# Respacing the attention passes and the segment search over the conv tiles, a shorter conv sort, and LayerNorm closings at other sort steps, in a one-layer graph network kernel

## Chip, cores and metric

One core of a Trainium2 chip runs the whole layer in one launch. The metric is the device time in microseconds of one execution. Engines are named as in the profile: PE is TensorE (PEld its weight loads), DVE is VectorE, ACT is ScalarE, POOL is GpSimd, SP issues plain DMAs.

## What is computed

The input `x` has 6250 nodes of 256 numbers; (`src`, `dst`) are 100,000 edges, and a second edge list of 131,072 is cut by clipping to the same nodes.

```
xn = layernorm(x)
x  = x + relu(xn @ w0 + segment_sum((xn @ w1)[dst], src))     # conv
       + linear_attention(xn)                                 # q, k = elu(.) + 1; context = k^T v; 8 heads
x  = x + mixture(layernorm(x))     # graph attention (GAT) scores choose 2 of 4 experts per node
```

The conv sums the message rows of a node's neighbours; the graph attention takes a segment maximum, a segment sum of exponentials and a weighted sum over the second edge list; then each node gets two of four expert MLPs (256 to 512 to 256, GELU).

## The kernel before

The nodes lie in 49 blocks of 128 (`NB`). The kernel is written with one instruction stream per engine, and the order of work is laid out by hand: each loop on each engine has the same index, and `if k == ...` says after which tile of a group an operation is issued. Semaphores order the engines; each engine runs its own list in order, so an instruction that waits holds up everything behind it on that engine.

**Stage 1, about 0 to 286 us.** DVE sorts the conv edge keys (target and source in one number, 128 x 1024) with a bitonic network, `sort_keys`: 55 stages inside the rows (`order_pairs`, two operations of 128x512 each, L616 and L617; `step` counts the yields), and then, for q = 1 to 7, a turned part: the keys are copied with a sign (L650), PE transposes them into PSUM (`turn_keys`, L1493), ACT evicts half of them (`evict_turn`, L1238), DVE orders the turned halves (L633, L634) and some stages more, writes L663 and L664, all is turned back, and six stages follow. `c_srt.out` and `c_srt.turned` count these hand-overs. Meanwhile ACT makes LayerNorm sums (49 blocks) and, once DVE has given it `nmean` (L684), the squares (49 blocks, L1252). DVE closes them: variance (L687), then reciprocal (L690) and `nbias` (L691) behind ACT's square root (L1260). These closings are put between sort steps 32, 48 and 50. With `norm_ready`, ACT normalises blocks (L1266), PE transposes and projects them (`block_a`, L1480), ACT evicts, and SP stores x_n, the messages and own terms (L412 to L416). The first 14 blocks (`EARLY_BLOCKS`) go ahead of the first turn on PE and on ACT, and three blocks between two turns after it. Behind the last sort stage PE transposes the keys once more (L1526), and DVE derives from them the gather indices `cidx` (L709), the low bits of the targets, the block of every tile (through `last_i`, `last_f` and eight matmuls, L1531), and `same`; then it signals `conv_sorted` (L717).

**Stage 2, the loop over conv tiles, about 286 to 1466 us.** 104 groups (`GROUPS`) of 8 tiles (`G`); a tile is 128 sorted edges of one block of targets. `g` is the group, `k` the tile in it (a "slot"). POOL gathers 128 message rows per tile (L558) into a ring of 16 (`ROWS_RING`) and waits with tile n for PE's tile n - 16. PE multiplies them with a one-hot matrix (L1541) into one of three banks (`BANKS`) and waits with tile n for DVE's tile n - 3. DVE makes the one-hots of a group (`conv_onehots`, L720), adds each tile to the running sum (`conv_add`, L731), and ACT copies it away (`keep_run`, L1322). Between these lie, in the same loop,
- the sort of the GAT keys, at slots 1, 4, 7 (`SORT_AT`), until about group 58, with its turns three tiles later;
- pass 1 of the attention (groups 0 to 48): `project_k`, `project_v`, `context` on PE, `exps_b`, `evict_v` on ACT, `elu` (L739, L744) and `add_bias` (L749) on DVE;
- pass 2 (from group 51, `PASS2`): `project_q` (8 matmuls L1480), `exps_b`, `elu`, `attend` (L1587), `normalisers` and `scale_heads` (L765 to L770), `transpose_att` (L1475), `evict_att` (L1316), `project_att` (4 matmuls L1480), `add_attention` (L782). `project_q(u)` waits for `add_attention(u-2)`, `project_att(u-1)` for `evict_att(u-1)` and `elu(NB+u)`;
- the segment search (from group 61, `SEARCH_AT`), a block every 6 tiles: `find_rows` on DVE (L817, L818), `select_rows` on PE (L1604, L1608), `count_rows` on DVE (L826).

**Stage 3, about 1466 us to the end.** Second LayerNorm, target terms scattered by POOL, then experts on PE beside the GAT sums on DVE with POOL's gathers of GAT rows (about 1500 to 2640), and the merge. The change touches none of this.

The functions that the diff touches:

Of the kernel before, what the change touches and what calls it, by code (L numbers as in the profile page):

```python
# [166 lines left out]
def layer(nc, io):  # L167
    ctx = ExitStack()
    with ctx:
# [155 lines left out]
        g_srt = Sort(*g_sort, sem("gat_keys_out"), sem("gat_keys_turned"), sem("gat_keys_half"))  # L325
        last_ready, last_spread, conv_sorted = sem("last_ready"), sem("last_spread"), sem("conv_sorted")
# [188 lines left out]
        def _(pool):  # L515
# [48 lines left out]
            pool.wait_ge(conv_sorted, 1)  # L564
# [28 lines left out]
        def _(dve):  # L593
# [42 lines left out]
            def sort_keys(srt):  # L636
# [10 lines left out]
                for q in range(1, QD + 1):  # L647
# [16 lines left out]
                    V.tensor_tensor(to_hi, lo_, hi_, ALU.max).then_inc(srt.out, 1)  # L664
                    yield
# [15 lines left out]
            for step, _ in enumerate(sort_keys(c_srt)):  # L681
                if step == 32:
                    dve.wait_ge(a_stats, NB)
                    V.tensor_scalar(nmean[:], sums[:], -1 / D, None, ALU.mult).then_inc(mean_ready, 1)  # L684
                if step == 48:
                    dve.wait_ge(a_stats, 2 * NB)
                    V.tensor_scalar(ssq[:], ssq[:], 1 / D, EPS, ALU.mult, ALU.add).then_inc(var_ready, 1)  # L687
                if step == 50:
                    dve.wait_ge(std_ready, 1)
                    do(V.reciprocal(rstd[:], std[:]))  # L690
                    V.tensor_tensor(nbias[:], nmean[:], rstd[:], ALU.mult).then_inc(norm_ready, 1)  # L691

            final = c_srt.buffer(SORT_STAGES)
            V.memset(signal_word[:], 0.0).then_inc(c_srt.out, 1)
            last8 = final.bitcast(I32).rearrange("p (k l) -> p k l", l=P)[:, :, P - 1]
            do(V.tensor_scalar(last_i, last8, SRC_BITS + 7, 63, ALU.logical_shift_right, ALU.bitwise_and))
            V.tensor_scalar(last_f, last_i, float(NB - 1), None, ALU.min).then_inc(last_ready, 1)

# [8 lines left out]
            dve.wait_ge(c_srt.turned, 4 * QD + 1)  # L707
            keys_t = in_tile_order(ps[:, 6:8, :].bitcast(I32))
            do(V.tensor_scalar(tiled(cidx), keys_t, IDS, None, ALU.bitwise_and))  # L709
# [159 lines left out]
            for g in range(GROUPS):  # L869
                for k in range(G):  # L870
                    n = g * G + k
                    conv_add(n)
                    if k == 0 and g + 1 < GROUPS:
                        conv_onehots(g + 1)
# [8 lines left out]
                    if g == PASS2 - 1 and k == 2:  # L883
                        finish_context()
                        attention_columns()
# [3 lines left out]
                    if k == 1 and 0 <= u - 1 < NB:  # L889
                        normalisers(u - 1)  # L890
                        scale_heads(u - 1)
                    if k == 5 and 0 <= u < NB:
# [3 lines left out]
                    if g >= SEARCH_AT:  # L896
                        i = (g - SEARCH_AT) * G + k
                        b, at = divmod(i, SEARCH_EVERY)
                        if at == 1 and b < NB:
                            find_rows(b)  # L900
# [329 lines left out]
        def _(act):  # L1230
# [63 lines left out]
            for i in range(2 * QD):  # L1294
                evict_turn(c_srt, i)
# [30 lines left out]
            for g in range(GROUPS):  # L1326
# [4 lines left out]
                for k in range(G):  # L1331
# [4 lines left out]
                    if g < NB:  # L1336
                        if k == 3:
                            exps_b(g)
                        if k == 5:
                            evict_v(g)  # L1340
                    u = g - PASS2
                    if k == 3 and 0 <= u < NB:
# [126 lines left out]
        def _(pe):  # L1469
# [53 lines left out]
            final = c_srt.buffer(SORT_STAGES)  # L1523
            pe.wait_ge(c_srt.out, 4 * QD + 1)
            for k in range(W // P):
                ins = T(ps[:, 6 + k // 4, k % 4 * P:(k % 4 + 1) * P], final[:, k * P:(k + 1) * P], ident[:])  # L1526
            ins.then_inc(c_srt.turned, 1)
# [91 lines left out]
            for g in range(GROUPS):  # L1619
                for k in range(G):  # L1620
# [4 lines left out]
                    if g < NB:  # L1625
                        if k == 1:
                            project_k(g)
                        if k == 3:
                            project_v(g)
                    if k == 0 and 0 <= g - 1 < NB:  # L1630
                        context(g - 1)
                    u = g - PASS2
                    if k == 1 and 0 <= u < NB:
                        project_q(u)
                    if k == 3 and 0 <= u - 1 < NB:
                        transpose_att(u - 1)
                    if k == 6 and 0 <= u - 1 < NB:
                        project_att(u - 1)
                    if k == 7 and 0 <= u < NB:
                        attend(u)  # L1640
# [154 lines left out]
```

## Time and profile before

| | us |
|---|---|
| median of three runs (lowest to highest) | 2758.33 (2757.13 to 2760.40) |
| the profiled execution's own time | 2759.71 |
| its span, first to last instruction | 2757.5 |
| DVE busy | 2151.3 (78%) |
| PE busy | 2169.0 (79%) |
| POOL busy | 1777.1 (64%) |
| ACT busy | 933.3 (34%) |

Times below are microseconds from the span's start; durations of one instruction are in ns where the row says so. Busy shares are averages over stages with different limits, so a stage has to be read by itself: which engine never waits there, and which wait ends last. A row's idle time is that of the engine just before the instruction, with what released it.

### The profile page before, as it was taken

The page shows a single profiled execution, that of the slowest core. Times are in us where ns is not written, and L with a number is a line of the kernel's source. Part 1 is how long each engine was busy: PE and PEld are TensorE (multiplying, and loading weights), DVE is VectorE, ACT ScalarE, POOL GpSimd, SP SyncE. Part 2 cuts the span into 40 slices and gives each one's busy share as a digit, 9 for nine tenths or more (in the row PEclk, how much of TensorE's full clock was granted, in tenths as well). Part 3 has the DMA queues.
Part 4 walks back from the last instruction along what each step waited for, and adds up shares of the span by engine and source line. Part 5 has one row for each costly group of instructions (what it writes and reads, how often), then busy time and mean ns, then how long its engine had stood idle before and what let it go on. Part 6 is the DMA issues. An engine that isn't in the chain of part 4 may idle for free.

```text
span 2757.5 us, 35848 instructions
## 1 busy us (share of the span) xinstructions
PE 2169.0 (79%) x10545; PEld 1649.3 (60%) x10545; DVE 2151.3 (78%) x4492; ACT 933.3 (34%) x2608; POOL 1777.1 (64%) x1751
## 2 busy tenths in 40 slices
PE   0674777777777666666666999999999999999458
PEld 0332455545544544544455988888888888888356
DVE  8588787777877777777778368888888888888684
ACT  4641233333333333333335422222222222222155
POOL 0000677777777776766673777777777777777560
PEclk9986787899897899999996799999999999999669
DMA  5331233333333333333335111222222222111434
GB/s 176 117 112 57 82 106 104 105 105 107 102 105 105 107 108 104 106 104 106 104 100 187 21 41 46 47 54 47 46 47 67 46 47 46 24 24 24 129 118 167
DMA packets 148063, 237.70 MB, mean 86 GB/s; under 512 B 43240, under 2 KB 107740, under 8 KB 147616
## 3 DMA queue, kind: packets, MB, share of 16 engines
q0 software_dynamic: 68192, 119.51, 18.3%
q1 hardware_dynamic: 79680, 115.90, 12.2%
q8 instruction: 88, 1.44, 0.2%
q14 instruction: 103, 0.84, 0.1%
HBM read 174.80 MB, written 60.45 MB: 85 GB/s over the span
## 4 chain that ended last, share of the span: by engine, by line
POOL 37%; PE 19%; DVE 17%; issue 16%; DMA 7%; ACT 3%; ACTq 1%; DVEq 0%; POOLq 0%
POOL work L558 35%; PE ps L1541 6%; DMA work<-messages,work 6%; PE ps L1480 6%; DVE work L731 4%; DVE acc L616 3%; DVE acc L617 2%; POOL first_target_terms L575 2%; PE ps L1758 2%; ACT acc L1322 1%; PE ps L1493 1%; PE ps L1608 1%; ACT acc L1252 1%; PE ps L1741 1%; DVE x_sb L782 1%
## 5 line engine op out<-in xcount | busy, mean ns | idle before, releaser
L558 POOL DMA_INDIRECT work<-messages,work x832 | 883.0, 1061 | 570.4 <-DVE signal_word L717 277.6
L558 POOL DMA_INDIRECT work<-gat_rows,work x784 | 784.9, 1001 | 238.9 <-issue 238.9
L1541 PE MATMUL ps<-work 128*128 128x256 f32 x1664 | 555.8, 438 | 157.2 <-DMA work<-messages,work 113.9
L1322 ACT ACTIVATE acc<-work 128x256 f32 x832 | 346.6, 417 | 792.8 <-DVE work L731 732.7
L731 DVE SCALAR_TENSOR_TENSOR work<-work,ps 128x256 f32<-128x256 f32 x831 | 396.1, 477 | 252.3 <-PE ps L1541 226.3
L1541 PEld LDWEIGHTS ps<-work 128*128 128x128 f32 x1664 | 308.5, 210 | 317.3 <-DMA work<-messages,work 210.6
L1386 ACT ACTIVATE work<-ps,b_col 128x128 f32<-128x128 f32 x784 | 224.1, 369 | 738.9 <-PE ps L1480 738.5
L1480 PEld LDWEIGHTS ps<-acc,work 128*128 128x128 f32 x3136 | 382.6, 193 | 51.2
L1480 PE MATMUL ps<-acc,work 128*128 128x128 f32 x3136 | 383.4, 276 | 0.0
L1686 PE MATMUL ps<-work 128*128 128x256 f32 x1568 | 371.0, 379 | 0.7 <-ACT work L1386 0.7
L1711 PE MATMUL ps<-hrow,work 128*128 128x400 f32 x960 | 357.4, 500 | 0.5 <-DVE work L1032 0.5
L1480 PE MATMUL ps<-work 128*128 128x256 f32 (+1 forms) x980 | 233.1, 372 | 143.9 <-DVE x_sb L782 75.2
L1686 PEld LDWEIGHTS ps<-work 128*128 128x128 f32 x1568 | 283.0, 190 | 31.4 <-ACT work L1386 0.9
L1480 PEld LDWEIGHTS ps<-work 128*128 128x128 f32 x980 | 172.6, 209 | 201.7 <-issue 93.3
L1032 DVE TENSOR_TENSOR work<-ps,work 128x400 f32<-128x400 f32 x480 | 259.6, 561 | 21.7 <-PE ps L1711 11.8
L1040 DVE TENSOR_REDUCE work<-work 128x16 f32<-128x784 f32 x240 | 232.8, 970 | 8.3
L1711 PEld LDWEIGHTS ps<-hrow,work 128*128 128x128 f32 x960 | 172.5, 190 | 82.6 <-DVE work L1032 3.5
L950 DVE TENSOR_TENSOR work<-ps,work 128x256 f32<-128x256 f32 x148 | 62.6, 423 | 108.6 <-PE ps L1686 107.2
L720 DVE TENSOR_TENSOR work<-iota_h,work 128x1024 f32<-128x1024 f16 x104 | 127.3, 1224 | 0.0
L1480 PE MATMUL ps<-acc 128*128 128x512 f32 x196 | 99.9, 636 | 0.0
L1005 DVE TENSOR_TENSOR_SCAN work<-work 128x64 f32<-128x64 f32 x320 | 94.3, 366 | 2.1
L616 DVE TENSOR_TENSOR acc<-acc 128x512 f32<-128x512 f32 x132 | 91.3, 692 | 4.6
(293 smaller groups left out, 2395.0 us busy)
## 6 DMA issues: line engine op xcount, KB each, us to landing
experts_out<-work SPq DMA_DIRECT2D x37, 512.0 KB, 2.7
work<-experts_out SPq DMA_DIRECT2D x37, 512.0 KB, 6.2
work<-messages,work POOLq DMA_INDIRECT x832, 2.8
work<-x_n_t SPq DMA_DIRECT2D x98, 128.0 KB
work<-gat_rows,work POOLq DMA_INDIRECT x784
running_sums<-work SPq DMA_DIRECT2D x16, 768.0 KB, 4.6
x_n_t<-acc SPq DMA_DIRECT2D x49, 128.0 KB, 1.8
messages<-acc SPq DMA_DIRECT2D x49, 128.0 KB, 1.7
```

Of the source, the lines that this page charges most:

```text
L558: gp.indirect_dma_start(out=dest, out_offset=None, in_=table, in_offset=bass.IndirectOffsetOnAxis(ap=column, axis=0)).then_inc(arrived, 16)
L616: st.did(V.tensor_tensor(to_lo, lo_, hi_[:, :, ::-1] if mirrored else hi_, ALU.min))
L720: V.tensor_tensor(oh[g % 2].rearrange("p (a b) -> p a b", b=P), iota_h[:].rearrange("p (a b) -> p a b", a=1).broadcast_to((P, G, P)), dlo[ ...
L731: V.scalar_tensor_tensor(run[n % R_RING], run[(n - 1) % R_RING], same[:, n:n + 1], ps[:, 5 + n % BANKS, 0:D], ALU.mult, ALU.add).then_inc( ...
L1032: ins = V.tensor_tensor(picked3[:, :, a:b], ps[:, 4 + (2 * n + h) % 3, 0:(b - a) * HW].rearrange("p (t r) -> p r t", r=HW), hi_mask[:, i * ...
L1040: do(V.tensor_reduce(R[c % R_BUFS][:, at:at + HW], picked3, AX.X, ALU.add))
L1322: A(acc[:, bass.ds(at, D)], run[n % R_RING], ACT.Copy).then_inc(conv_kept, 1)
L1386: ins = A(hT[n % 2][:, c * P:(c + 1) * P], ps[:, n % 2, c * P:(c + 1) * P], ACT.Gelu, bias=b1_col[:, e * FC + c:e * FC + c + 1])
L1480: ins = M(out, left[c], right[c], start=(c == 0), stop=(c == C - 1))
L1541: M(ps[:, 5 + n % BANKS, 0:D], oh[n // G % 2][:, n % G * P:(n % G + 1) * P], rows[n % ROWS_RING], start=True, stop=True).then_inc(conv_psu ...
L1686: ins = M(ps[:, 2 + n % 2, 0:D], hT[n % 2][:, f * P:(f + 1) * P], w2[:, (e * FC + f) * D:(e * FC + f + 1) * D], start=(f == 0), stop=(f == ...
L1711: M(ps[:, 4 + (2 * n + h) % 3, 0:(b - a) * HW], made_oh[n // 2 % 2][:, n % 2 * P:(n % 2 + 1) * P], hrow3[:, a:b, 0:HW], start=True, stop=T ...
```

## The change

Five edits. (1) The DVE closings of the first LayerNorm move from sort steps 32, 48 and 50 to 15, 36 and 38. (2) The conv sort stops ahead of its last turned step (`return` in `sort_keys` for the conv keys at q = 7): each group of 128 keys is then complete but not ordered within itself. Turned as they lie, the keys have each tile on the 128 partitions, so the last stages, ACT's last eviction and the eight final transposes go; the largest key of each tile comes from a maximum over the turned keys in PSUM. (3) A new semaphore `sources_ready` lets POOL's gathers go as soon as `cidx` is there; PE and ACT still wait for `conv_sorted`. (4) The operations of both attention passes and the one-hots sit behind other tiles of a group, on PE, ACT and DVE. (5) `find_rows` is issued for the next block of the search, behind the tile `at == 3`, not behind tile `at == 1` for its own.

```diff
--- before.py
+++ after.py
@@ -323,6 +323,7 @@
         dve_step = sem("dve_step")
         c_srt = Sort(*c_sort, sem("conv_keys_out"), sem("conv_keys_turned"), sem("conv_keys_half"))
         g_srt = Sort(*g_sort, sem("gat_keys_out"), sem("gat_keys_turned"), sem("gat_keys_half"))
+        sources_ready = sem("sources_ready")
         last_ready, last_spread, conv_sorted = sem("last_ready"), sem("last_spread"), sem("conv_sorted")
         a_stats, mean_ready, var_ready, std_ready, norm_ready = (sem(n) for n in (
             "a_stats", "mean_ready", "var_ready", "std_ready", "norm_ready"))
@@ -561,7 +562,7 @@
 
             for k in range(4):
                 pool.wait_ge(a_stored[k], 48 * ((NB + 3 - k) // 4))
-            pool.wait_ge(conv_sorted, 1)
+            pool.wait_ge(sources_ready, 1)
             for n in range(CONV_NT):
                 if n >= ROWS_RING:
                     pool.wait_ge(conv_psum, n - ROWS_RING + 1)
@@ -662,6 +663,8 @@
                     st.settle()
                     V.tensor_tensor(to_lo, lo_, hi_, ALU.min).then_inc(srt.out, 1)
                     V.tensor_tensor(to_hi, lo_, hi_, ALU.max).then_inc(srt.out, 1)
+                    if q == QD and srt is c_srt:
+                        return
                     yield
                     yield
                     order_turned(srt, srt.buffer(stage), P // 2, 2 * q, True)
@@ -679,23 +682,18 @@
             do(V.tensor_copy(ident_h[:], ident[:]))
             build_keys(c_srt, conv_edges_in, 16 * 6, PAD_SOURCE)
             for step, _ in enumerate(sort_keys(c_srt)):
-                if step == 32:
+                if step == 15:
                     dve.wait_ge(a_stats, NB)
                     V.tensor_scalar(nmean[:], sums[:], -1 / D, None, ALU.mult).then_inc(mean_ready, 1)
-                if step == 48:
+                if step == 36:
                     dve.wait_ge(a_stats, 2 * NB)
                     V.tensor_scalar(ssq[:], ssq[:], 1 / D, EPS, ALU.mult, ALU.add).then_inc(var_ready, 1)
-                if step == 50:
+                if step == 38:
                     dve.wait_ge(std_ready, 1)
                     do(V.reciprocal(rstd[:], std[:]))
                     V.tensor_tensor(nbias[:], nmean[:], rstd[:], ALU.mult).then_inc(norm_ready, 1)
 
-            final = c_srt.buffer(SORT_STAGES)
-            V.memset(signal_word[:], 0.0).then_inc(c_srt.out, 1)
-            last8 = final.bitcast(I32).rearrange("p (k l) -> p k l", l=P)[:, :, P - 1]
-            do(V.tensor_scalar(last_i, last8, SRC_BITS + 7, 63, ALU.logical_shift_right, ALU.bitwise_and))
-            V.tensor_scalar(last_f, last_i, float(NB - 1), None, ALU.min).then_inc(last_ready, 1)
-
+            keys = c_srt.buffer(TURNS[-1][1])
             kb = W // P // 2
 
             def in_tile_order(ap):
@@ -704,9 +702,14 @@
             def tiled(ap):
                 return ap.rearrange("q (p k) -> q p k", k=W // P)
 
-            dve.wait_ge(c_srt.turned, 4 * QD + 1)
-            keys_t = in_tile_order(ps[:, 6:8, :].bitcast(I32))
-            do(V.tensor_scalar(tiled(cidx), keys_t, IDS, None, ALU.bitwise_and))
+            dve.wait_ge(c_srt.out, 4 * QD)
+            keys_t = keys.bitcast(I32).rearrange("q (k p) -> q p k", p=P)[:, 0:CONV_NT // (W // P)]
+            V.tensor_scalar(tiled(cidx), keys_t, IDS, None, ALU.bitwise_and).then_inc(sources_ready, 1)
+            dve.wait_ge(c_srt.turned, 4 * QD)
+            do(V.tensor_reduce(last_f.rearrange("p (j b) -> p b j", b=2),
+                               ps[:, 0:2, :].rearrange("p b (j x) -> p b j x", x=P), AX.X, ALU.max))
+            do(V.tensor_scalar(last_i, last_f.bitcast(I32), SRC_BITS + 7, 63, ALU.logical_shift_right, ALU.bitwise_and))
+            V.tensor_scalar(last_f, last_i, float(NB - 1), None, ALU.min).then_inc(last_ready, 1)
             do(V.tensor_scalar(tiled(low_i), keys_t, SRC_BITS, P - 1, ALU.logical_shift_right, ALU.bitwise_and))
             do(V.tensor_copy(dlo, low_i))
             dve.wait_ge(last_spread, 1)
@@ -870,7 +873,7 @@
                 for k in range(G):
                     n = g * G + k
                     conv_add(n)
-                    if k == 0 and g + 1 < GROUPS:
+                    if k == 3 and g + 1 < GROUPS:
                         conv_onehots(g + 1)
                     if k in SORT_AT:
                         next(sorting, None)
@@ -880,24 +883,26 @@
                         if g < XG:
                             dve.wait_ge(bp_in, 16)
                         add_bias(g // XG)
-                    if g == PASS2 - 1 and k == 2:
+                    if g == PASS2 - 1 and k == 5:
                         finish_context()
                         attention_columns()
                     u = g - PASS2
                     if k == 0 and 0 <= u - 2 < NB:
                         add_attention(u - 2)
-                    if k == 1 and 0 <= u - 1 < NB:
+                    if k == 2 and 0 <= u - 1 < NB:
                         normalisers(u - 1)
                         scale_heads(u - 1)
-                    if k == 5 and 0 <= u < NB:
+                    if k == 6 and 0 <= u < NB:
                         elu(NB + u)
                     if SEARCH_AT - 2 <= g < SEARCH_AT and k in (0, 2, 5):
                         next(deriving, None)
                     if g >= SEARCH_AT:
                         i = (g - SEARCH_AT) * G + k
                         b, at = divmod(i, SEARCH_EVERY)
-                        if at == 1 and b < NB:
-                            find_rows(b)
+                        if i == 0:
+                            find_rows(0)
+                        if at == 3 and b + 1 < NB:
+                            find_rows(b + 1)
                         if at == 4 and b < NB:
                             count_rows(b, 0)
                         if at == 5 and b < NB:
@@ -1292,7 +1297,8 @@
             for t in range(EARLY_BLOCKS):
                 block_a(t)
             for i in range(2 * QD):
-                evict_turn(c_srt, i)
+                if i + 1 < 2 * QD:
+                    evict_turn(c_srt, i)
                 for t in range(EARLY_BLOCKS + i * PER_TURN, min(EARLY_BLOCKS + (i + 1) * PER_TURN, NB)):
                     block_a(t)
 
@@ -1334,12 +1340,12 @@
                     if n in turn_at:
                         evict_turn(g_srt, turn_at[n])
                     if g < NB:
-                        if k == 3:
+                        if k == 4:
                             exps_b(g)
-                        if k == 5:
+                        if k == 7:
                             evict_v(g)
                     u = g - PASS2
-                    if k == 3 and 0 <= u < NB:
+                    if k == 4 and 0 <= u < NB:
                         exps_b(NB + u)
                     if k == 5 and 0 <= u - 1 < NB:
                         evict_att(u - 1)
@@ -1520,11 +1526,6 @@
                 turn_keys(c_srt, i)
                 for t in range(EARLY_BLOCKS + i * PER_TURN, min(EARLY_BLOCKS + (i + 1) * PER_TURN, NB)):
                     block_a(t)
-            final = c_srt.buffer(SORT_STAGES)
-            pe.wait_ge(c_srt.out, 4 * QD + 1)
-            for k in range(W // P):
-                ins = T(ps[:, 6 + k // 4, k % 4 * P:(k % 4 + 1) * P], final[:, k * P:(k + 1) * P], ident[:])
-            ins.then_inc(c_srt.turned, 1)
             pe.wait_ge(last_ready, 1)
             pe.wait_ge(a_w_ready, NB)
             for k in range(W // P):
@@ -1623,21 +1624,21 @@
                     if n in turn_at:
                         turn_keys(g_srt, turn_at[n])
                     if g < NB:
-                        if k == 1:
+                        if k == 2:
                             project_k(g)
-                        if k == 3:
+                        if k == 5:
                             project_v(g)
-                    if k == 0 and 0 <= g - 1 < NB:
+                    if k == 3 and 0 <= g - 1 < NB:
                         context(g - 1)
                     u = g - PASS2
-                    if k == 1 and 0 <= u < NB:
+                    if k == 0 and 0 <= u - 1 < NB:
+                        attend(u - 1)
+                    if k == 2 and 0 <= u < NB:
                         project_q(u)
-                    if k == 3 and 0 <= u - 1 < NB:
+                    if k == 4 and 0 <= u - 1 < NB:
                         transpose_att(u - 1)
-                    if k == 6 and 0 <= u - 1 < NB:
+                    if k == 7 and 0 <= u - 1 < NB:
                         project_att(u - 1)
-                    if k == 7 and 0 <= u < NB:
-                        attend(u)
                     if g >= SEARCH_AT:
                         b, at = divmod((g - SEARCH_AT) * G + k, SEARCH_EVERY)
                         if at == 2 and b < NB:
```

## Rows read from the trace of the kernel before

**Rows 1.** Windows, all engines: the edge loop and the stage behind it.
```profile
286.00:1466.00 1180.00, 848.82 (x3491) 589.15 (x3491) 915.76 (x2047) 406.68 (x1055) 881.78 (x831) 0.90 0.37 104
...
1500.00:2640.00 1140.00, 1095.07 (x6239) 907.40 (x6238) 918.62 (x1841) 329.95 (x972) 857.80 (x853) 0.95 0.21 47
```
(Columns: window, length, busy time and count of PE, PEld, DVE, ACT, POOL; PE clock, DMA share, GB/s.)

**Rows 2.** The page's chain of waits, by line.
```profile
POOL work L558 35%; PE ps L1541 6%; DMA work<-messages,work 6%; PE ps L1480 6%; DVE work L731 4%; DVE acc L616 3%; DVE acc L617 2%; POOL first_target_terms L575 2%; PE ps L1758 2%; ACT acc L1322 1%; PE ps L1493 1%; PE ps L1608 1%; ACT acc L
```

**Rows 3.** Gathers L558 alone: windows (length, POOL busy, count), then the line's durations.
```profile
284.00:866.00 582.00, 457.06 (x409) 0.85 0.37 104
866.00:975.00 109.00, 84.93 (x80) 0.84 0.37 106
975.00:1461.00 486.00, 341.05 (x345) 0.98 0.37 104
...
L558 POOL DMA_INDIRECT work<-messages,work x345: 940/946/1978, 974.8 to 1459.5; - x173
```

**Rows 4.** POOL's waits, 284 to 866 and then 975 to 1461 (total us, times, longest).
```profile
POOL work L558 <- issue: 81.1, 266, 0.3
POOL work L558 <- PE ps L1541: 43.3, 142, 0.3
...
POOL work L558 <- PE ps L1541: 91.0, 170, 1.8
POOL work L558 <- issue: 53.7, 175, 0.7
```

**Rows 5.** Timeline of DVE, 56 to 117 us: closings and first turned step.
```profile
56.98 0.18 DVE L684 TENSOR_SCALAR nmean<-sums 128x49 f32<-128x49 f32 x1
...
81.42 0.19 DVE L687 TENSOR_SCALAR ssq<-ssq 128x49 f32<-128x49 f32 x1 [3.12 <-ACT acc L1252]
...
84.05 0.46 DVE L690 RECIPROCAL rstd<-std 128x49 f32<-128x49 f32 x1
...
116.25 0.69 DVE L633 TENSOR_TENSOR acc<-ps,acc 128x512 f32<-128x512 f32 x1 [25.39 <-ACT acc L1238]
```

**Rows 6.** Timeline of ACT: last sum, square root, first eviction for the sort.
```profile
30.97 0.19 ACT L1252 ACTIVATION_READ_ACCUMULATOR acc<-x_sb 128x1 f32 x1
...
81.40 1.28 ACT L1260 ACT_TABLE_LOAD   x1
82.69 0.25 ACT L1260 ACTIVATE std<-ssq 128x49 f32<-128x49 f32 x1
...
115.38 0.76 ACT L1238 ACTIVATE acc<-ps 128x256 f32<-128x256 f32 x2
```

**Rows 7.** Timelines of SP, DVE and POOL around the sort's end.
```profile
242.97 0.44 SPq L416 DMA_DIRECT2D own_terms<-acc  x1
...
262.95 0.68 DVE L664 TENSOR_TENSOR acc<-acc 128x512 f32<-128x512 f32 x1
...
277.02 1.02 DVE L709 TENSOR_SCALAR work<-ps 128x832 int32<-128x832 int32 x1 [1.77 <-PE ps L1526]
...
284.61 1.26 POOL L558 DMA_INDIRECT work<-messages,work  x1 [277.63 <-DVE signal_word L717]
```

**Rows 8.** Timeline, 1109 us: a gather beside the one-hots.
```profile
1109.08 1.22 DVE L720 TENSOR_TENSOR work<-iota_h,work 128x1024 f32<-128x1024 f16 x1
1109.18 1.93 POOL L558 DMA_INDIRECT work<-messages,work  x1 [0.30 <-issue]
```

**Rows 9.** Waits of all engines, 975 to 1433 us.
```profile
DVE work L731 <- PE ps L1541: 85.7, 103, 2.8
...
PE ps L1480 <- DVE x_sb L782: 61.0, 40, 2.0
PE ps L1480 <- ACT work L1316: 51.1, 40, 1.7
...
PE ps L1604 <- DVE work L818: 23.6, 37, 1.4
```

**Rows 10.** Groups of DVE instructions, 975 to 1433 us: the one-hots.
```profile
L720 DVE TENSOR_TENSOR work<-iota_h,work 128x1024 f32<-128x1024 f16 x40 | 49.5, 1236 | 0.0
```

## Prediction

> **What bounds the kernel now.** I read the profile by stages first, then the chain of waits, then one line closely. [rows 1] The edge loop (about 286 to 1466 us) is 43% of the span; the expert stage after it has TensorE busy in 1095 of 1140 us and is touched by no edit, so I let it move as a block. [rows 2] The chain of waits names GpSimd's gathers (L558) first, with 35% (both gather stages together), so in the edge loop I look at GpSimd and not at the busier VectorE.
>
> [rows 3, 4] give the loop in three stretches, all rows of L558. A gather takes at least 0.945 us (its median in the third stretch) and 0.305 lies before the next one: 1.25 us per tile is GpSimd's floor. In the first stretch (pass 1, 409 gathers) the mean gather is 457.06/409 = 1.118 us, and the idle time besides the 277.6 us before the first one is 81.1 + 43.3 = 124.4 us, or 0.304 each: GpSimd never waits for anybody, it is the bound, and what it loses is stretch, 0.173 us per gather. The second stretch is the same (84.93/80 = 1.062 us). In the third (345 gathers, segment search) the stretch is only 0.044 us, but idle is 91.0 + 53.7 = 144.7 us, 40 more than 345 x 0.304: here the ring of 16 rows is full and GpSimd waits for TensorE's tiles. The period there is 486/345 = 1.409 us.
>
> **Part 1, LayerNorm closings.** [rows 5] DVE reaches step 32 at 56.98 and step 48 at 81.42 - 3.12 = 78.30 us, so a sort stage takes 1.33 us, and at step 48 it waits 3.12 us for the squares. [rows 6] The sums are ready at 31.16. Step 15 is 17 stages ahead of step 32: 56.98 - 17 x 1.32 = 34.5, so the mean there waits for nothing (3.3 us of cover). The squares (24.2 us from nmean to the square root's table load at 81.40) then end at 58.9. Step 36 is four stages past step 32, at about 62.3: no wait either. The square root (1.5 us: 81.40 to 82.94) fits in the two stages (2.6 us) to step 38. That step comes 12 stages ahead of step 50 and without the 3.12 us: 84.05 - 15.9 - 3.12 = 65.0. ScalarE's normalising starts 19.0 us earlier. What gates the sort next is its first transpose, which TensorE and ScalarE reach only after 14 LayerNorm blocks: [rows 5, 6] DVE idles 25.39 us until the eviction at 115.38. From step 50 the sort has four stages and a copy of 0.9 us to do, about 90.9, so it is now ready at 87.7, and the eviction comes at 96.3: the idle time shrinks to 9.5 us and does not vanish. **Gain 19.0 us**, bounds 16 (if the square root's table load is late) and 19.2.
>
> **Part 2, the end of the conv sort.** [rows 7] Call X the end of the last L664, 263.63. Now follow a transpose, an eviction, one turned step and six stages, eight more transposes, and then the column work; gathers start on `conv_sorted`, at 284.61 = X + 21.0. After the change the first thing is the source indices, one operation on 832 elements (1.02 us from PSUM now), and GpSimd waits for that alone: first gather at X + 2.0. The stores it also waits for are issued by 243.4 and land well before X; both move together. **19.0 us earlier.** Removed besides: 14 DVE instructions and one ScalarE eviction pair. Added: a maximum over 1024 PSUM columns (1.26 us, by L709's rate) and two tiny operations, which now lie beside the first gathers, as does the column work up to `conv_sorted` (about X + 10.5). TensorE's first tile comes near X + 12, when seven gathers are out; the ring holds 16, so GpSimd is not stopped. More DVE work lies over the first gathers (index casts, `same`); I give 1.2 us back. Parts 1 and 2: 36.8 us.
>
> **Part 3, spacing in the loop.** No instruction is added; what changes is how many tiles lie between an operation on one engine and its partner on another. TensorE can be at most three tiles ahead of DVE (three banks), so a partner two or three slots behind costs it little, one slot a real wait. [rows 9] In the search stretch, 40 groups, TensorE waits 61.0 us for add_attention (project_q one slot behind it, and the one-hots in front), 51.1 for evict_att (project_att one slot behind) and 23.6 for find_rows (search matmul one slot behind); DVE idles 85.7 us on TensorE, 2.1 a group. The change makes these distances two, two and five, and moves the one-hots from slot 0 to 3. One distance stays short: project_att (slot 7) also waits for elu (now slot 6, was 5 with project_att in 6), so it still waits for DVE. Price: removing the first and third takes about 1.2 us of DVE's idle per group, leaving a loop near 10.2 (if elu costs nothing) to 10.9 us a group, against 11.3 now.
>
> GpSimd then becomes the bound again: 1.25 us plus stretch. [rows 8] shows what stretch is: the one-hots (two SBUF inputs) run from 1109.08 to 1110.30, and a gather that began at 1109.18 took 1.93 us, 0.81 past their end; if it begins in front of them it takes 0.95. One such operation of 1.24 us per group [rows 10], met at random, costs 1.24 x 1.24 / 2 = 0.77 us per group, 0.095 per gather at most; the third stretch now shows 0.044, the second (sorts in it too) 0.117. I take 0.08, between them, so 1.33 us per tile; with the TensorE and DVE loop's 10.2 to 10.9 us beside it I write 1.34. **Gain (1.409 - 1.34) x 345 = 24 us**, bounds -8 (the new waits cost more than the old) and 40 (all of the wait gone, no more stretch). The second stretch hides behind GpSimd: TensorE falls back in it and the ring takes that up.
>
> In pass 1 the spacing is priced at 0. GpSimd covers every wait there, and the order of long DVE operations is only turned round: sorts stay at slots 1, 4, 7, the one-hots lie between 3 and 4 instead of 0 and 1, with a sort right behind them in both. If that cover goes, the pass is bound by DVE. Bounds +15 and -15 us (a fifth of the 71 us of stretch).
>
> The Trainium skill (SBUF — State Buffer, Who interferes with whom) says that the port pair shared by DVE and GpSimd is an exclusive lock, held for a whole instruction by whoever issued first. By that rule (the stretched gather agrees) a gather that is no longer held back by TensorE meets more of these locks; if it met the one-hots each time, part 3 would give 8 us and not 24.
>
> **Sum.** 19.0 + 17.8 + 24 = 60.8 us off the profiled execution's 2759.7 (span 2757.5 and 2.2 around it): 2698.9. The median of the runs is 1.4 below that execution, so 2697.
>
> **Rivals.**
> A, the search stays gated (0.18): the elu wait of project_att, which is still one slot, sets the period. For it: 51.1 us of waits stand there now. Against it: the larger wait, 61.0, is at another place. Gain in part 3 about 5: 2716.
> B, each group's one-hots meet a gather (0.06): period 1.25 + 0.985/8 + 0.01 = 1.383, gain 9: 2712.
> C, the closings give nothing (0.04), as the change would then not do what it says: the early statistics are late, DVE waits at step 15. Against it, 3.3 us of cover. 2716.
> D, pass 1 loses stretch too (0.05), since the burst sort, one-hots, sort is followed by free slots: 20 more, 2677.
> E, slower (0.06): lock resonance in pass 1. If each group's three sort pairs and one-hots all begin just in front of a gather, stretch is 0.985 + 3 x 0.69 (the length of a sort operation, [rows 7]) = 3.06 us per group and not 1.38: 86 us over 51 groups, against 37 from parts 1 and 2 and 9 from part 3: 2798. It decides from a mean gather of about 1.15 us over the loop (now 883/832 = 1.061): 77 us of gain and waits over 832. Against it: gathers and DVE drift against each other now, and slots keep their order.
> My forecast has 0.61.
>
> **How the numbers follow.** The time is the forecast's. The range, 2674 to 2724, holds its bounds but the outermost, A to D at their points, and leaves out E and the far ends of part 3. A difference of 0.2% (5.5 us) is about what this measurement can tell from none. Faster by more: forecast and A to D, 0.94; E's lower edge gives 0.01 within; slower 0.05.
>
> **What would show it.** Part 1: nmean near 34.5, nbias near 65.5, the DVE wait before the first turned step 9 to 10 us. Part 2: first gather 2 us behind the last L664, near 246.6. Part 3: in the search, GpSimd's idle time per gather back at 0.305 (forecast), or above it with TensorE waiting at project_att (A); stretch 0.08 (forecast) or over 0.13 (B); in pass 1 still 0.17 with no wait (E if over 0.3). The expert stage should keep its length; if it changes by over 5 us, the block shift was wrong.

## The result and the profile after

The changed kernel takes 2707.7 us (median of four runs, 2705.2 to 2711.0) beside 2757.7 for the kernel before; the ratio is 0.9824, 95% interval 0.9811 to 0.9836, so 48.5 us (45 to 52) are gone and not the 60.8 of the sum. (The two medians lie 50.0 us apart; gains below all go by the ratios.) Its profiled execution has a span of 2709.2 us, 48.3 less. Its lines from 323 on are shifted by up to six: L559 is the gather, L707 the source indices, L734 the running sum, L747 elu's second half, L1486 the projections, L1542 the tile's matmul.

The closings and the first turned step, in the timeline of DVE, against [rows 5]:
```profile
34.43 0.18 DVE L687 TENSOR_SCALAR nmean<-sums 128x49 f32<-128x49 f32 x1
...
62.33 0.18 DVE L690 TENSOR_SCALAR ssq<-ssq 128x49 f32<-128x49 f32 x1
...
64.99 0.46 DVE L693 RECIPROCAL rstd<-std 128x49 f32<-128x49 f32 x1
...
97.97 0.69 DVE L634 TENSOR_TENSOR acc<-ps,acc 128x512 f32<-128x512 f32 x1 [10.23 <-ACT acc L1243]
```
No closing waits (no bracket), and the wait in front of the first turned step is 10.23 us, not 25.39. The step is 18.3 us earlier. The end of the sort, timelines of DVE and then of GpSimd, against [rows 7]:
```profile
245.32 0.89 DVE L707 TENSOR_SCALAR work<-acc 128x832 int32<-128x832 int32 x1
246.74 1.23 DVE L709 TENSOR_REDUCE acc<-ps 128x8 f32<-128x1024 f32 x1 [0.54 <-PE ps L1499]
...
247.11 1.16 POOL L559 DMA_INDIRECT work<-messages,work  x1 [240.14 <-DVE work L707]
```
The first gather comes at 247.11 (246.6 was forecast), 37.5 us earlier. So the edge loop had its lead; what became of it is in the gathers alone (window, length, POOL busy, count), against [rows 3]:
```profile
246.00:826.00 580.00, 454.56 (x409) 0.86 0.36 104
826.00:938.00 112.00, 87.63 (x81) 0.82 0.36 105
938.00:1414.00 476.00, 340.88 (x344) 0.90 0.37 106
```
The stretch per gather (busy time by count, less the 0.945 us of an undisturbed one) is 0.166, 0.137 and 0.046 us. The first stretch is 3 us shorter than before from its first gather on, the second one is 2 us longer, the third takes 8.5 us less for the same gathers, where 24 were forecast. GpSimd's waits in it, against [rows 4]:
```profile
POOL work L559 <- issue: 75.9, 249, 0.3
POOL work L559 <- PE ps L1542: 59.2, 95, 2.7
```
135.1 us less 344 x 0.304 leaves 30 us of waiting, where 40 stood before and none was forecast. The waits of all engines, 945 to 1390 us (40 groups), against [rows 9], say for what:
```profile
DVE work L734 <- PE ps L1542: 77.8, 61, 2.7
...
PE ps L1486 <- DVE work L747: 68.8, 40, 4.2
```
The three waits of PE before (61.0 for add_attention, 51.1 for evict_att, 23.6 for find_rows) are gone from the list, and one has come, for elu, 1.7 us per group and up to 4.2: project_att is in slot 7, elu in slot 6. Two smaller ones grew or came: 28.7 us for the running sum (L734; 5.5 before) and 11.5 for scale_heads (L773). All of PE's waits listed are 109 us, where 141 stood before. DVE's own idle time fell from 85.7 to 77.8 us only. One such place in the timeline:
```profile
1194.58 0.42 DVE L747 SCALAR_TENSOR_TENSOR work<-ps,work 128x256 f32<-128x256 f32 x1
1194.73 0.95 POOL L559 DMA_INDIRECT work<-messages,work  x1 [0.30 <-issue]
1194.92 0.47 DVE L734 SCALAR_TENSOR_TENSOR work<-work,ps 128x256 f32<-128x256 f32 x1
1195.15 2.04 PE L1486 MATMUL ps<-work 128*128 128x256 f32 x4 [2.25 <-DVE work L747]
...
1196.99 1.06 PE L1542 MATMUL ps<-work 128*128 128x256 f32 x2
...
1198.09 0.48 DVE L734 SCALAR_TENSOR_TENSOR work<-work,ps 128x256 f32<-128x256 f32 x1 [2.69 <-PE ps L1542]
...
1198.32 0.94 POOL L559 DMA_INDIRECT work<-messages,work  x1 [1.39 <-PE ps L1542]
```
It is read downwards: TensorE stands 2.25 us until elu's end, then runs project_att and the next tile; DVE has meanwhile used up its tiles and idles 2.69 us; the ring is full, and GpSimd waits 1.39 us. These matmuls ran at the lower clock (granted 0.50 from 1195.0 to 1198.2 us, that is 1.2 GHz): 2.04 us for the four of project_att and 1.06 for a tile, where other groups show 1.10 and 0.59. By these rows about 1.4 us (an estimate) of this one delay are the clock's. The pattern repeats every three groups: the wait for elu is about 1.2, 1.6 and 2.25 us, and the four matmuls take 1.10, 1.10 and about 2.05. The window 1030 to 1300 us of the kernel before, and then of the changed one (columns as in [rows 1]):
```profile
1030.00:1300.00 270.00, 186.62 (x964) 133.62 (x965) 211.90 (x571) 92.52 (x239) 187.43 (x191) 1.00 0.37 105
```
```profile
1030.00:1300.00 270.00, 204.87 (x978) 150.41 (x977) 215.28 (x576) 91.21 (x240) 189.96 (x193) 0.91 0.37 106
```
The mean granted clock of this stretch fell from 1.00 to 0.91, in an engine whose waits over the 40 groups are now fewer and longer (93 of 1.17 us on average, the longest 4.2; before, 131 of 1.08, the longest 2.0). The expert stage is unchanged (1094.6 us of PE busy in 1140, window 1452 to 2592, against 1095.1), so the block behind the loop moved as a block.

### The profile page after: what moved, and what is told of

It is laid out like the page before. It is cut to its first block, busy times and chain, and to the rows that moved or that the text cites. A ratio compares the mean times of both kernels' runs of the same rounds, so it can differ in the third digit from the quotient of the medians.

```text
span 2709.2 us, 35815 instructions
## 1 busy us (share of the span) xinstructions
PE 2187.2 (81%) x10537; PEld 1664.7 (61%) x10537; DVE 2142.6 (79%) x4478; ACT 928.5 (34%) x2606; POOL 1776.6 (66%) x1751
## 4 chain that ended last, share of the span: by engine, by line
POOL 39%; PE 20%; DVE 16%; issue 15%; DMA 7%; ACT 2%; ACTq 0%; DVEq 0%; POOLq 0%
POOL work L559 36%; DMA work<-messages,work 7%; PE ps L1542 6%; PE ps L1486 6%; DVE work L734 4%; DVE acc L617 3%; DVE acc L618 2%; PE ps L1759 2%; POOL first_target_terms L576 2%; PE ps L1609 1%; ACT acc L1328 1%; PE ps L1499 1%; PE ps L1588 1%; PE ps L1742 1%; DVE work L747 1%
## 5 line engine op out<-in xcount | busy, mean ns | idle before, releaser
L559 POOL DMA_INDIRECT work<-messages,work x832 | 883.1, 1061 | 523.6 <-DVE work L707 240.1
L559 POOL DMA_INDIRECT work<-gat_rows,work x784 | 784.7, 1001 | 238.9 <-issue 238.9
L1542 PE MATMUL ps<-work 128*128 128x256 f32 x1664 | 567.9, 442 | 198.4 <-DMA work<-messages,work 130.4
L734 DVE SCALAR_TENSOR_TENSOR work<-work,ps 128x256 f32<-128x256 f32 x831 | 396.1, 477 | 232.8 <-PE ps L1542 202.4
L1542 PEld LDWEIGHTS ps<-work 128*128 128x128 f32 x1664 | 308.8, 212 | 379.3 <-DMA work<-messages,work 216.3
L1486 PEld LDWEIGHTS ps<-acc,work 128*128 128x128 f32 x3136 | 383.0, 193 | 51.1
L1486 PE MATMUL ps<-acc,work 128*128 128x128 f32 x3136 | 383.8, 276 | 0.0
L1687 PE MATMUL ps<-work 128*128 128x256 f32 x1568 | 371.0, 380 | 0.4 <-ACT work L1392 0.4
L1486 PE MATMUL ps<-work 128*128 128x256 f32 (+1 forms) x980 | 248.5, 391 | 81.4 <-DVE work L747 80.8
L1687 PEld LDWEIGHTS ps<-work 128*128 128x128 f32 x1568 | 283.3, 191 | 30.9 <-ACT work L1392 0.6
L1486 PEld LDWEIGHTS ps<-work 128*128 128x128 f32 x980 | 187.1, 220 | 125.6 <-ACT work L1322 62.3
L1486 PE MATMUL ps<-acc 128*128 128x512 f32 x196 | 102.5, 650 | 0.0
L617 DVE TENSOR_TENSOR acc<-acc 128x512 f32<-128x512 f32 x126 | 87.2, 692 | 4.3
```

The source lines that it names most:

```text
L559: gp.indirect_dma_start(out=dest, out_offset=None, in_=table, in_offset=bass.IndirectOffsetOnAxis(ap=column, axis=0)).then_inc(arrived, 16)
L617: st.did(V.tensor_tensor(to_lo, lo_, hi_[:, :, ::-1] if mirrored else hi_, ALU.min))
L734: V.scalar_tensor_tensor(run[n % R_RING], run[(n - 1) % R_RING], same[:, n:n + 1], ps[:, 5 + n % BANKS, 0:D], ALU.mult, ALU.add).then_inc( ...
L1486: ins = M(out, left[c], right[c], start=(c == 0), stop=(c == C - 1))
L1542: M(ps[:, 5 + n % BANKS, 0:D], oh[n // G % 2][:, n % G * P:(n % G + 1) * P], rows[n % ROWS_RING], start=True, stop=True).then_inc(conv_psu ...
L1687: ins = M(ps[:, 2 + n % 2, 0:D], hT[n % 2][:, f * P:(f + 1) * P], w2[:, (e * FC + f) * D:(e * FC + f + 1) * D], start=(f == 0), stop=(f == ...
```

## Experiments

Gains are ratios to the kernel before on the same chip, times 2758 us; their intervals are about 4 us to either side. "Third stretch" is that of the segment search, as above.

**1. The parts one by one.** The closings alone are the three step numbers. The tail alone is all edits of the conv sort and `sources_ready`, with the closings at 32, 48 and 50. The spacing alone is the loop's edits.

> The kernel before with the LayerNorm closings alone moved to steps 15, 36 and 38. Theory (the three parts add up, the edge loop is bound by GpSimd's gathers and only shifts): 18 to 19 us faster than before, DVE's wait ahead of its first turned step 25.4 -> about 10 us, first gather near 266. Rival (what is gained early is given back at the later turns or in the loop): under 10 us faster.

> The kernel before with the shorter conv sort and the early start of the gathers alone (closings at 32, 48, 50 and the loop as before). Theory: first gather near 266, 18 to 20 us faster than before. Rival (the first gathers are stretched by the column work, or the loop starts late and gives it back): under 12 us faster.

> The kernel before with the spacing of the loop alone. Theory (the three parts add up; 9 us came in the segment search and 2 elsewhere): 9 to 13 us faster. Rival 1 (the spacing works fully on its own, and something of the other parts holds it back): 20 us faster or more. Rival 2 (what the search gained came with the earlier start, not with the spacing): within 4 us of before.

Measured: closings 0.9935 (17.9 us; first gather 266.3), tail 0.9937 (17.4 us; first gather 266.1), spacing 0.9921 (0.9907 to 0.9935; 21.8 us). The first two come out 0.1 and 0.6 us under their theory's range, less than their intervals. The third lies over its theory's range and in that of rival 1: alone, the spacing does more than within the whole change. The sum, 57 us, is 9 more than the whole change brings; taking the four intervals as independent, about 7 us of such a difference could be chance, so the overlap is likely and its size is not known. (The traced execution of the closings alone was 12 us shorter than that kernel's median, so its loop is not read here.)

**2. The distance from elu to project_att.**
```diff
-                    if k == 6 and 0 <= u < NB:
+                    if k == 5 and 0 <= u < NB:
                         elu(NB + u)
```
One kernel has this edit alone, on top of the change; one has exps_b back at slot 3 besides.

> The changed kernel with exps_b at slot 3 and elu at slot 5 in pass 2, so that project_att (slot 7) stands two slots behind elu and not one. Theory (this one-slot distance is what still holds the search): TensorE's wait for L747 falls from 1.7 to under 0.8 us per group, GpSimd's wait beyond 0.305 us per gather falls from 30 to under 15 us, 10 to 20 us faster than the changed kernel (2688 to 2698). Rival (the search is slow because TensorE is at the lower clock more often, 0.90 against 0.98): the wait moves to another matmul, within 4 us of the changed kernel.

> The changed kernel with elu alone back at slot 5 in pass 2 (exps_b stays at slot 4). Theory (the distance from elu to project_att is what counts): most of the last run's gain, 25 to 34 us faster than the changed kernel (2675 to 2683 beside a before of about 2758). Rival (elu now waits on DVE for exps_b one slot ahead of it, so DVE's own waits take the place of TensorE's): under 17 us faster than the changed kernel.

Measured: 0.9702 (0.9684 to 0.9720) with both and 0.9702 (0.9688 to 0.9717) with elu alone, 34 us less than the changed kernel. The first theory gave 10 to 20 us and was too small; the second, made with the first result known, gave 25 to 34. The search stretch with elu alone, its gathers, GpSimd's waits, and TensorE's wait for elu (945 to 1370 us):
```profile
932.50:1382.50 450.00, 345.01 (x344) 0.94 0.39 112
```
```profile
POOL work L559 <- issue: 64.6, 212, 0.3
POOL work L559 <- PE ps L1542: 40.2, 132, 0.3
```
```profile
PE ps L1486 <- DVE work L747: 16.7, 22, 1.2
```
104.8 us in 344 gaps is the bare 0.305 each: GpSimd does not wait once. The search went from 476 to 450 us with one slot number, 26 of the 34 us. The second stretch is 1.5 us shorter, and pass 1 is 4 us shorter, though its code is the same. From the first gather to the 410th, pass 1 takes 579.8 us in the changed kernel and 575.9, 578.9 and 577.2 in three others with the same pass 1 (elu alone, both, and the first kernel of experiment 6), so 4 us there say nothing.

The distance from elu to project_att is the cause shown: TensorE's wait for elu fell from 68.8 to 16.7 us in 40 groups. The clock as the whole cause falls. Over about 40 groups, TensorE is busy for 315.6 us in the kernel before (975 to 1433 us), for 336.8 in the changed one (945 to 1390) and still for 335.0 with elu at 5 (945 to 1370); so the slower matmuls remain almost in full, and the time went all the same. The granted clock of the stretch is 0.94, under the 0.98 of before, and costs nothing here, as TensorE is no longer on the path. How much of the waits of 2.25 us and more it made in the changed kernel was not measured by itself.

**3. project_att's distances in the kernel before.** project_att alone goes from slot 6 to 7. That lengthens two distances, from elu and from evict_att, both to two slots.

> The kernel before with project_att alone moved from slot 6 to slot 7, everything else as before; elu (slot 5) and evict_att (slot 5) are then two slots ahead of it. Theory (this distance is what holds the search, in the kernel before as in the changed one): GpSimd's wait in the search falls from 40 to under 20 us, 15 to 30 us faster than before. Rival (before the change add_attention's one-slot distance to project_q holds it by itself): under 8 us faster.

Measured: 0.9932 (0.9918 to 0.9947), 18.8 us. GpSimd's wait in the third stretch is 66.5 + 55.4 - 344 x 0.305 = 17 us instead of 40:
```profile
POOL work L558 <- PE ps L1541: 66.5, 162, 2.0
POOL work L558 <- issue: 55.4, 182, 0.3
```
So one number of the whole respacing, set in the old layout, does about as much as all of it (21.8 us in experiment 1). The whole moves elu along with project_att and leaves that distance at one slot, which is the likely reason; this kernel does not tell elu's distance from evict_att's. TensorE's wait for add_attention stays (53.9 us in 37 waits, before 61.0 in 40), and the one for find_rows grows (49.8 in 39, before 23.6 in 37): one distance hands its wait on to the next.

**4. What stretches a gather.** On top of the kernel with exps_b at 3 and elu at 5, groups 4 to 47 get two idle operations each, behind tiles 2 and 5: with two SBUF inputs (`tensor_tensor` of `iota_f` with itself, 128x512) or with one (`tensor_reduce` of it).

> The kernel with exps_b at 3 and elu at 5, and two more DVE operations of 128x512 f32 (about 0.69 us) with two SBUF inputs in each of groups 4 to 47 (their output is used by nothing). Theory (a DVE operation with two SBUF inputs holds up a gather that starts under it): stretch per gather in pass 1 rises from 0.166 by 0.03 to 0.05 us, all of pass 1 is 11 to 19 us longer, and GpSimd has still no wait. Rival (stretch has another cause): stretch stays within 0.01 of 0.166.

> The same with two reductions over 128x512 f32 instead (one SBUF input, about the same length). Theory: stretch per gather in pass 1 stays within 0.01 of 0.166, pass 1 keeps its length within 4 us. Rival (any DVE operation, or DVE's load as such, stretches gathers): as the run with two inputs, 0.03 to 0.05 more.

The gathers of pass 1, with two inputs and then with one:
```profile
246.00:827.00 581.00, 455.63 (x409) 0.85 0.36 104
```
```profile
246.00:815.50 569.50, 444.19 (x409) 0.87 0.37 106
```
Both operations take 0.68 us. Each kernel was executed once (2680.5 and 2670.3 us). Two inputs cost 11.5 us more than one in pass 1, 0.028 us per gather: the direction is the theory's, and its size is near the lower edge. But neither value is where it was expected: against a base of 0.166 (0.158 with elu alone at 5), stretch is 0.169 with two inputs, which is the rival's value, and 0.141 with one, under both theory and rival.

Single gathers say what the means hide. One beside an added operation (L879), with two inputs and then with one:
```profile
454.79 0.68 DVE L879 TENSOR_TENSOR work<-iota_f 128x512 f16<-128x512 f32 x1
455.01 1.28 POOL L559 DMA_INDIRECT work<-messages,work  x1 [0.30 <-issue]
```
```profile
450.09 0.68 DVE L879 TENSOR_REDUCE work<-iota_f 128x4 f32<-128x512 f32 x1
450.31 0.95 POOL L559 DMA_INDIRECT work<-messages,work  x1 [0.30 <-issue]
```
With two inputs, 30 gathers begin 0.04 to 0.5 us behind the start of an added operation; they take 1.09 to 1.44 us, and every one ends 0.81 to 0.83 us behind that operation's end. With one input there are 29, and all take 0.94 or 0.95 us. The two operations also differ in how much they write, but L634, which writes 128x512 with one of its two inputs in PSUM, leaves the gathers under it at 0.95. So the second SBUF input is what holds a gather. It costs about 11 us in all, the difference of the pair. The rest is the sort: gathers held by its operations (L617, L618) are stretched by 34 us in pass 1 of the base and by 26 in both of these kernels. An added operation that holds no gather itself shifted the sort's operations against the gathers, and a mean over random starts gives the size of a stretch only roughly.

The Trainium skill (SBUF — State Buffer, Who interferes with whom) has `tensor_reduce` never contending on trn2 and `tensor_tensor` with two SBUF inputs contending with reads of GpSimd; the pair of runs agrees. The same section infers that `tensor_tensor` would not stand in the way of descriptor generation, which writes. A gather was held all the same; it also reads its indices from SBUF, and no run here separates the two.

The stronger test takes the long operation apart: one-hots made tile by tile, in each slot for the tile eight further, on top of elu at 5.
```diff
-                V.tensor_tensor(oh[g % 2].rearrange("p (a b) -> p a b", b=P),
...
+                V.tensor_scalar(oh[n // G % 2][:, n % G * P:(n % G + 1) * P], iota_h[:], dlo[:, n:n + 1], None,
                                 ALU.is_equal).then_inc(conv_oh, 1)
...
-                    if k == 3 and g + 1 < GROUPS:
-                        conv_onehots(g + 1)
+                    if g + 1 < GROUPS:
+                        conv_onehot(n + G)
```


> The kernel with elu at slot 5, and the one-hots of a group (one DVE operation of 1.22 us, two SBUF inputs) made as eight operations of 128 columns, one behind each tile of the group before (tensor_scalar, the target's low bits as a float32 column). Theory (a gather that begins under such an operation waits for its end, so long operations cost by their square): stretch per gather falls, in the search from 0.059 to under 0.03 us and in pass 1 from 0.158 to about 0.12, GpSimd still never waits, 15 to 35 us faster than with elu at 5 alone. Rival (eight starts cost DVE more than one operation saves GpSimd, DVE becomes the bound and GpSimd waits): no gain or slower.

Measured: 0.9552 (0.9539 to 0.9565), 41 us less than with elu at 5 alone and more than the 15 to 35 of the theory. Groups of DVE instructions in pass 1, and then the gathers' windows:
```profile
L723 DVE TENSOR_SCALAR work<-iota_h,work 128x128 f32<-128x128 f16 x388 | 115.5, 298 | 0.0
```
```profile
246.50:802.00 555.50, 430.46 (x409) 0.87 0.38 109
...
909.50:1340.00 430.50, 325.69 (x343) 0.97 0.41 117
```
The eight operations are busy 8 x 0.298 = 2.4 us per group where one took 1.22, and yet the kernel is faster: stretch falls to 0.107 in pass 1 and to 0.005 in the search, where a tile now takes 1.254 us, GpSimd's floor.

The edit changes the kind of operation along with its length (`tensor_scalar` has one SBUF tensor as input), so either could be the reason. The trace tells them apart, for the short operation does hold gathers:
```profile
913.44 0.28 DVE L723 TENSOR_SCALAR work<-iota_h,work 128x128 f32<-128x128 f16 x1
913.52 1.02 POOL L559 DMA_INDIRECT work<-messages,work  x1 [0.30 <-issue]
```
This gather, too, ends 0.82 us behind the operation's end. Of 22 that begin 0.08 to 0.14 us behind the start of such an operation, 18 are stretched, none beyond 1.02 us. A gather that begins later finds less than about 0.14 us of the operation left, and 0.14 + 0.81 is the 0.95 that it takes anyway; one that begins in the operation's first 0.07 us is not held (58 of 59). So it is the length that counts: a short operation is over before it can cost a gather more than 0.07 us, where the one of 1.22 us in [rows 8] cost 0.985.

**5. The early start of the gathers.** `sources_ready` goes, the shorter sort stays.
```diff
-            pool.wait_ge(sources_ready, 1)
+            pool.wait_ge(conv_sorted, 1)
```


> The changed kernel, but GpSimd's gathers wait for conv_sorted again (the shorter sort stays). Theory (the loop is bound by GpSimd from its first gather, so its start moves the end one for one): first gather 8.5 to 10 us later than in the changed kernel, 7 to 10 us slower than it. Rival (the first gathers run ahead of a TensorE that starts later anyway): within 3 us of the changed kernel.

Measured: 0.9824 (0.9809 to 0.9839), the same as the changed kernel; my theory fell. The first gather is 9.3 us later, the last one 0.6 us:
```profile
255.50:830.50 575.00, 449.74 (x409) 0.84 0.36 105
830.50:941.50 111.00, 86.62 (x81) 0.83 0.37 106
941.50:1414.80 473.30, 341.02 (x344) 0.90 0.37 107
```
In this pair of traces, 5 us of the lead are given back in pass 1, where stretch is 0.155 against 0.166, and about 3 in the search, in which GpSimd waits 27 us and not 30. That the lead is lost is measured (a difference of 0 us, with 5 to either side, for 9.3 us of lead); where and why is not. The 5 us of pass 1 are hardly more than its spread of 4 us between kernels with the same pass 1 (experiment 2). That GpSimd, started earlier, only waits longer once its ring is full is my reading for the search, and the tail alone of experiment 1 speaks against it: it contains the same early start, GpSimd waits 44 us in its search, and yet 17.4 of its 18.5 us of lead arrive. The overlap of experiment 1 may be the same loss; that stays open too.

**6. Fewer blocks ahead of the first turn.** `EARLY_BLOCKS` 10 for 14, with elu at 5, and then with one-hots by tile too.

> The kernel with elu at slot 5 and 10 LayerNorm blocks, not 14, ahead of the conv sort's first turn. Theory (after the earlier closings DVE still waits 10 us there for four blocks too many): DVE's wait falls to 2 to 4 us, everything behind it is 7 to 8 us earlier, 5 to 9 us faster than with elu at 5 alone. Rival (the later blocks then hold up the turns or the stores that the gathers wait for): under 3 us faster.

> Elu at slot 5, one-hots by tile, and 10 early blocks together. Theory (GpSimd's gathers bound the loop from end to end, so what comes ahead of them and what each costs add up): 5 to 9 us faster than with one-hots by tile alone (2637), first gather near 240.5, stretch in the search under 0.01. Rival (the earlier start is given back in pass 1, as where the gathers waited for conv_sorted): within 3 us of it.

Measured: 0.9680 (6 us less than elu at 5 alone; DVE's wait 3.0 us instead of 10.2, first gather 240.3, all of it carried to the last gather), and 0.9514 (0.9496 to 0.9531), 2625.3 us: 10 us less than one-hots by tile, a little over the 5 to 9 expected and not clear of them, with the first gather at 238.3. Here GpSimd is the bound from end to end and the lead arrives at the end, other than in experiment 5; but here it is also a lead of all engines, and there of GpSimd alone. This is the fastest version, 134 us under the kernel before and 85 under the changed one.

## Why the prediction was nearly right, and where it missed

The sign, the places of parts 1 and 2 and GpSimd as the bound of pass 1 were right. The time, 10.7 us over the forecast, lies in the range, but nearer to rival A's 2716 than to the forecast's 2697, and the mechanism of part 3 was rival A's.

Part 1 was worked out to within a microsecond: nmean at 34.43 (34.5), reciprocal at 64.99 (65.0), wait 10.23 (9.5). Part 2: first gather at 247.1 (246.6). That this start is worth its full 17.8 us at the end is not shown: 9.3 us of it, the part from `sources_ready`, bring 0 us (5 to either side) in this kernel (experiment 5). At the end of the loop the trace has 37.5 us from the first gather, 2.5 from pass 1, -1.7 from the second stretch and 8.6 from the search, 46.9 together.

The step that failed is part 3's sum for the search: "removing the first and third takes about 1.2 us of DVE's idle per group", with GpSimd the bound again at 1.34 us per tile. DVE's idle time fell by 0.2 us a group, the period to 476/344 = 1.384 us, the gain to 8.5 us of 24. I had named the distance that stayed short, between elu and project_att, and put no price of its own on it. It cost 68.8 us of TensorE's time in 40 groups, more than evict_att's 51.1 at the same place before. Why more was not tested; in one group of three the matmuls around it ran at the lower clock. That is rival A, to which I gave 0.18, and its 5 us for part 3 was nearer than my 24. Rival B's stretch (0.123 for one-hots met each time) did not come: 0.046, and 0.058 when nothing holds the gathers back, where I had 0.08. (The 8 us that the prediction names for one-hots met each time, and the 9 us of rival B, are the same case; its sum gives 9.) Pass 1, priced at 0, gave 3 us, within its spread, and the second stretch took 2. Rival E did not come: the mean gather over the loop is 1.06 us, as before.

## What to carry to other kernels

In a loop with an order written by hand, list for each hand-over how many slots lie between giver and taker, and look at the shortest ones left. Moving both ends together leaves the distance as it was, and the wait that stays can be longer than any of those removed (68.8 us here, after 61.0, 51.1 and 23.6). Cut long VectorE operations that hold up GpSimd's gathers into short ones, even at more total time on an engine with slack. Do not count a lead of one engine at the start of a stage as a gain at its end before a run has shown it.

## What the runs showed of the hardware

A gather that began under a VectorE operation with two SBUF inputs ended 0.81 to 0.83 us behind that operation's end, 30 times of 30 in experiment 4, and was not stretched under a `tensor_reduce` of the same 0.68 us, 29 times of 29. A `tensor_scalar` of 0.28 us held gathers in the same way, by at most 0.07 us. With one operation of 1.22 us per group cut into eight of 0.298 us, the mean gather of the search fell from 1.003 to 0.950 us. TensorE's granted clock was lower, 0.91 for 1.00, in a stretch with more matmul time than before (204.9 against 186.6 us) and with fewer and longer waits.
